# Quantizing gate and up weights ahead of the state scans, end states between the exponents, other fills

**Trace summary.** The page is one execution under the profiler, slowest core; times in us unless marked ns, Lnnn a source line. Parts: engine busy times, 40 slices in busy tenths (PEclk is TensorE's granted clock), DMA queues, the critical chain, the costliest instruction groups (busy, mean ns, idle before and its releaser), DMA issues.

```text
span 88.9 us, 1791 instructions; the slowest of 8 cores (88.2 to 88.9 us)
## 1 busy us (share of the span) xinstructions
PE 76.4 (86%) x642; PEld 63.5 (71%) x642; DVE 65.0 (73%) x150; ACT 51.7 (58%) x117; POOL 54.5 (61%) x71
## 2 busy tenths in 40 slices
PE   2999999999989779395899999999799968869940
PEld 2999887556857657274779998879599955469930
DVE  2465479599994899694999999995388752799521
ACT  0922186858689459979979887787421131244030
POOL 6249994000999997999999999900024791362050
PEclk9999999999999999999999999999999999999999
DMA  1997000000242705391000000000000000000002
GB/s 26 178 250 174 3 0 0 7 6 5 71 162 59 149 31 210 82 155 36 4 7 0 0 0 0 0 7 0 0 0 0 0 0 0 0 11 0 0 0 59
DMA packets 3805, 3.76 MB, mean 42 GB/s; under 512 B 506, under 2 KB 2772, under 8 KB 3796
## 3 DMA queue, kind: packets, MB, share of 16 engines
q1 hardware_dynamic: 3236, 3.17, 15.6%
q10 hardware_dynamic: 560, 0.48, 2.2%
HBM read 3.50 MB, written 0.15 MB: 41 GB/s over the span
## 4 chain that ended last, share of the span: by engine, by line
PE 52%; DVE 17%; POOL 10%; ACT 9%; issue 8%; POOLq 1%; DVEq 0%; ACTq 0%
PE bank L506 29%; DVE hs L899 7%; PE bank L590 6%; ACT bank L422 4%; PE bank L549 2%; PE bank L540 2%; ACT E L414 2%; PE bank L532 2%; POOL sc L347 2%; ACT hc L430 2%; POOL rs L342 2%; POOL sc L356 2%; POOL dB L321 1%; POOL E L219 1%; DVE E L219 1%
## 5 line engine op out<-in xcount | busy, mean ns | idle before, releaser
L506 PE MATMUL bank<-ident 128*128 128x128 f32 x204 | 29.9, 296 | 4.5 <-ACT hc L430 2.7
L506 PEld LDWEIGHTS bank<-ident 128*128 128x128 f32 x204 | 25.5, 153 | 8.2 <-ACT hc L430 4.6
L899 DVE TENSOR_TENSOR_SCAN hs<-bank,h0T,dB 128x256 f32<-128x256 f32 x32 | 21.8, 732 | 0.6 <-ACT bank L422 0.5
L321 POOL TENSOR_TENSOR dB<-du,Bbc 128x512 f32<-128x512 f32 x16 | 20.2, 1274 | 0.1
L422 ACT ACTIVATE bank<-delta,negA 128x256 f32<-128x256 f32 x32 | 13.9, 475 | 4.3 <-DVE hs L899 4.3
L219 POOL TENSOR_TENSOR E<-E,duT 128x512 f32<-128x512 f32 x8 | 10.2, 1271 | 0.7 <-ACT E L414 0.6
L506 PE MATMUL bank<-ident,hs 128*128 128x128 f32 x64 | 9.7, 274 | 0.6 <-DVE hs L899 0.6
L414 ACT ACTIVATE E<-bank 128x512 f32<-128x512 f32 x16 | 9.0, 596 | 2.1 <-PE bank L590 2.1
L506 PE MATMUL bank<-ident,hc 128*128 128x128 f32 x64 | 9.4, 273 | 0.0
L430 ACT ACTIVATE hc<-bank,Ct 128x256 f32<-128x256 f32 x21 | 8.8, 469 | 0.8 <-PE bank L506 0.8
L590 PE MATMUL bank<-diagA,rest 64*128 64x256 f32 x64 | 8.6, 399 | 0.3 <-ACT E L414 0.3
(11 more groups left out here) (156 smaller groups left out, 119.9 us busy)
## 6 DMA issues: line engine op xcount, KB each, us to landing
Bbc<-b_rows SPq DMA_DIRECT2D x7, 256.0 KB, 4.9
head<-in_head ACTq DMA_DIRECT2D x1, 320.0 KB, 5.1
Bbc<-b_rows SPq DMA_DIRECT2D x2, 128.0 KB, 4.6
wraw<-in_w_down SPq DMA_DIRECT2D x1, 176.0 KB, 4.4
xs<-in_x SPq DMA_DIRECT2D x1, 128.0 KB, 2.4
xs<-in_x ACTq DMA_DIRECT2D x1, 128.0 KB, 4.0
wraw<-in_w_gate SPq DMA_DIRECT2D x1, 128.0 KB, 4.0
wraw<-in_w_up SPq DMA_DIRECT2D x1, 128.0 KB, 3.9
```

What stands on the lines that cost most here:

```text
L321: nc.gpsimd.tensor_tensor(dB[:, state % HR], du1[:, :, :], row, ALU.mult).then_inc(S["dB_ready"], 1)
L506: return nc.tensor.matmul(out, src, ident[0:m, 0:m], start=start, stop=stop, is_transpose=True)
L899: nc.vector.tensor_tensor_scan(hs[:, state % HSR, dt], bank[DECAY[state % 2]][:, dt * W:(dt + 1) * W], dB[:, state % HR, dt], h0T[:, q, dt ...
```

**Timings so far.**

| | before |
|---|---|
| time, median of 3 runs | 90.73 us |
| profiled execution, its own time | 90.74 us |
| span of its slowest core, first to last instruction | 88.9 us |
| spans of the eight cores | 88.2 to 88.9 us |
| mean granted clock of the cores | 0.990 to 1.000 |
| TensorE busy | 76.4 us (86%) |
| VectorE busy | 65.0 us (73%) |
| GpSimd busy | 54.5 us (61%) |
| ScalarE busy | 51.7 us (58%) |
| first scan to last scan | 29.30 to 60.84 us |

**Computes.**

```python
# mamba: 256 inner channels, 16 states
delta = softplus(dt @ dt_w + dt_b);  A = -exp(A_log)
h[t] = exp(delta[t] * A) * h[t-1] + delta[t] * B[t] * u[t]     # per channel and state
y[t] = sum_n h[t, n] * C[t, n] + u[t] * D
...
def fp4_quant_dequant(x):                     # blocks of 16 along the last dim
    scale = jnp.maximum(jnp.max(jnp.abs(xb)) / 6.0, 1e-12)
    xn = xb / scale
    return GRID[searchsorted(MID, abs(xn))] * sign(xn) * scale
gate, up = x_q @ quant(w_gate).T, x_q @ quant(w_up).T          # w: 352 x 128
out = quant(silu(gate) * up) @ quant(w_down).T                 # w_down: 128 x 352
x = x + layernorm(out)
```

**Patch.** The early banks of exponents change so that two of them use bank 7, and the waits follow. Gate and up weights get maxima, quotients, rounding and scales ahead of the scans, through a new buffer `lifts`; the down weights get theirs inside the scans. The scale computations take three operands, with the floor from a constant tile. The weight load's one semaphore becomes three.

```diff
-WARM = (56, 12, 4, 14, 14)
+WARM = (56, 2, 4, 14, 2, 4)
...
         def gbank(b):
             early = b < EARLY and (b // 2) % 2 == 1
+            if b == EARLY - 2:
+                return TURNED[0]
             return (4 if early else 2) + b % 2
...  GpSimd
+            def quotients(part):
+                pool.wait_ge(S["wx_scaled"], part + 1)
+                nc.gpsimd.tensor_tensor(blocks(wraw[:, PART[part]]), blocks(wraw[:, PART[part]]), spread(recip_w[:, PBLK[part]]),
+                                        ALU.mult).then_inc(S["wx_ready"], 1)
+
+            def requantized(part):
+                pool.wait_ge(S["wr_ready"], part + 1)
+                nc.gpsimd.tensor_tensor(blocks(wt[:, PART[part]]), blocks(wt[:, PART[part]]), spread(sc_w[:, PBLK[part]]),
+                                        ALU.mult).then_inc(S["wq_ready"], 1)
+
+            quotients(0)
+            quotients(1)
             pool.wait_ge(S["mv1"], C + 1)
...
-            pool.wait_ge(S["wx_scaled"], 1)
-            for s in range(3):
-                nc.gpsimd.tensor_tensor(blocks(wraw[:, PART[s]]), blocks(wraw[:, PART[s]]), spread(recip_w[:, PBLK[s]]),
-                                        ALU.mult).then_inc(S["wx_ready"], 1)
+            pool.wait_ge(S["du1_ready"], 1)
+            requantized(0)
+            requantized(1)
...
-                if s in (6, 8, 10):
-                    part = (6, 8, 10).index(s)
-                    ...
+                if s == 4:
+                    quotients(2)
+                if s == 10:
+                    requantized(2)
...  ScalarE
+            def lifted(part):
+                act.wait_ge(S["wx_ready"], part + 1)
+                nc.scalar.activation(lifts[:, PART[part]], wraw[:, PART[part]], ACT.Abs, scale=MAGIC).then_inc(S["wM_ready"], 1)
+
             for c in range(C):
                 for dt in range(DT):
                     newest_tap(c, dt)
+            lifted(0)
             convolved(0, 0)
             convolved(0, 1)
             act.wait_ge(S["z_ready"], 1)
             nc.scalar.activation(flat(zs), bank[BANK["z"]][:, :], ACT.Silu).then_inc(S["zs_ready"], 1)
+            lifted(1)
...
-                    act.wait_ge(S["E_ready"], EARLY - 1 + state)
+                    act.wait_ge(S["E_ready"], 3 if state == 0 else EARLY)
...
-            for b in range(EARLY):
+            for b in range(EARLY - 2):
                 grown(b)
             ...
             decayed(0)
+            grown(EARLY - 2)
+            grown(EARLY - 1)
             decayed(1)
...
-                if s in (2, 4, 8):
-                    part = (2, 4, 8).index(s)
-                    ...
+                if s == 8:
+                    act.wait_ge(S["wx_ready"], 3)
+                    act.wait_ge(S["start_ready"], 3)
+                    nc.scalar.activation(bank[BANK["wM"]][:, 0:PART[2].stop - PART[2].start], wraw[:, PART[2]],
                                          ACT.Abs, scale=MAGIC).then_inc(S["wM_ready"], 1)
...  TensorE
             pe.wait_ge(S["E_ready"], 4)
+            pe.wait_ge(S["C_ready"], 1)
             exponents(3)
+            end_states(0)
             pe.wait_ge(S["E_ready"], 6)
             exponents(4)
-            end_states(0)
...
                 if state == 0:
-                    pe.wait_ge(S["C_ready"], 1)
+                    pe.wait_ge(S["E_ready"], EARLY - 1)
...
                 if s == 6:
-                    pe.wait_ge(S["wr_ready"], 2)
                     end_states(2)
...
             warm(Y, WARM[4])
             pe.wait_ge(S["sc2T_read"], C)
             for j in range(C):
+                if j == 1:
+                    warm(Y, WARM[5])
                 pe.wait_ge(S["low2_ready"], j + 1)
...  VectorE
+            def block_scales(part):
+                k = PBLK[part]
+                link(nc.vector.tensor_reduce(amax_w[:, k], blocks(wraw[:, PART[part]]), AX.X, ALU.max,
+                                             apply_absolute_value=True))
+                width = [P, k.stop - k.start]
+                link(nc.vector.scalar_tensor_tensor(recip_w[:, k], amax_w[:, k], NUDGE / 6.0, floors[:, 0:1].broadcast_to(width),
+                                                    ALU.mult, ALU.max))
+                nc.vector.reciprocal(recip_w[:, k], recip_w[:, k]).then_inc(S["wx_scaled"], 1)
+                nc.vector.scalar_tensor_tensor(sc_w[:, k], amax_w[:, k], 1.0 / 6.0, floors[:, 1:2].broadcast_to(width),
+                                               ALU.mult, ALU.max)
+
+            dve.wait_ge(S["floors_ready"], 1)
+            dve.wait_ge(S["rest_zeroed"], 1)
+            dve.wait_ge(S["wg_in"], 16 * 2)
+            block_scales(0)
             ...                                      # hT, both chunks
+            dve.wait_ge(S["wu_in"], 16 * 2)
+            block_scales(1)
             older_taps(0)
             older_taps(1)
+            def raised(part, big): ...               # wt = max(big, FLOOR) + wraw
+            def lowered(part, big): ...              # wt = max(big, FLOOR) - wt, reversed
+            dve.wait_ge(S["wM_ready"], 1)
+            raised(0, lifts[:, PART[0]])
+            lowered(0, lifts[:, PART[0]])
             ...                                      # Bt from bank 7
-            nc.vector.tensor_reduce(amax_w[:, 0:PBLK[1].stop], blocks(wraw[:, 0:PART[1].stop]), AX.X, ALU.max,
-                                    apply_absolute_value=True)
+            dve.wait_ge(S["wM_ready"], 2)
+            raised(1, lifts[:, PART[1]])
             ...                                      # xdbl, rest, du0
-            link(nc.vector.tensor_reduce(amax_w[:, PBLK[2]], ...))
-            link(nc.vector.tensor_scalar(recip_w[:, :], amax_w[:, :], NUDGE / 6.0, LEAST * NUDGE, ALU.mult, ALU.max))
-            nc.vector.reciprocal(recip_w[:, :], recip_w[:, :]).then_inc(S["wx_scaled"], 1)
-            nc.vector.tensor_scalar(sc_w[:, :], amax_w[:, :], 1.0 / 6.0, LEAST, ALU.mult, ALU.max)
+            lowered(1, lifts[:, PART[1]])
...
-                if state in (3, 5, 9):
-                    part = (3, 5, 9).index(state)
-                    ...
+                if state == 3:
+                    dve.wait_ge(S["wd_in"], 16)
+                    block_scales(2)
+                if state == 9:
+                    dve.wait_ge(S["wM_ready"], 3)
+                    raised(2, bank[BANK["wM"]][:, 0:PART[2].stop - PART[2].start])
+                    lowered(2, bank[BANK["wM"]][:, 0:PART[2].stop - PART[2].start])
```

More of the change, by code:

```diff
@@ L107, in program @@
         halves = sb("halves", [P, 4])
+        floors = sb("floors", [P, 2])
         var5 = sb("var5", [P, C])
@@ L111, in program @@
         wt = sb("wt", [P, WW])
+        lifts = sb("lifts", [P, 2 * NF * DM])
         amax_w, recip_w, sc_w = sb("amax_w", [P, WB]), sb("recip_w", [P, WB]), sb("sc_w", [P, WB])
@@ L159, in program @@
         amax2, recip2, sc2 = sb("amax2", [P, C, HB]), sb("recip2", [P, C, HB]), sb("sc2", [P, C, F])
-        names = ("cols_in head_in mix_in outw_in row_in dtw_in w_in out_done const_ready times_ready centre_ready epsr_ready ones_row rest_zeroed mask_zeroed "
+        names = ("cols_in head_in mix_in outw_in row_in dtw_in wg_in wu_in wd_in out_done const_ready times_ready floors_ready centre_ready epsr_ready ones_row rest_zeroed mask_zeroed "
                  "a_exp a_ready mask_ready diagA_ready diag_ready link_v link_g mv1 rs1 rs1_kept hn_ready hnT_ready "
@@ L167, in program @@
                  "dA_ready dB_ready scan_done hT2_ready hc_act hc_vec hc_used "
-                 "wx_scaled wx_ready wM_ready wr_ready wq_ready wT_ready wT_read "
+                 "wx_scaled wx_ready wM_ready wh_ready wr_ready wq_ready wT_ready wT_read "
                  "yg_ready oT_ready oTe_ready oc_ready outsr_ready ot_ready y2s_ready y3_ready r_ready "
@@ L232, in _ @@
                 sp.dma_start(wraw[:, o:o + (NF - 1) * DM].rearrange("p (i d) -> p i d", d=DM),
-                             w[0:full, :].rearrange("(i p) d -> p i d", p=P)).then_inc(S["w_in"], 16)
-                sp.dma_start(wraw[0:F - full, o + (NF - 1) * DM:o + NF * DM], w[full:F, :]).then_inc(S["w_in"], 16)
-            sp.dma_start(wraw[:, 2 * NF * DM:], w_down).then_inc(S["w_in"], 16)
+                             w[0:full, :].rearrange("(i p) d -> p i d", p=P)).then_inc(S[("wg_in", "wu_in")[s]], 16)
+                sp.dma_start(wraw[0:F - full, o + (NF - 1) * DM:o + NF * DM], w[full:F, :]).then_inc(S[("wg_in", "wu_in")[s]], 16)
+            sp.dma_start(wraw[:, 2 * NF * DM:], w_down).then_inc(S["wd_in"], 16)
             sp.dma_start(outw, mix_d[:, DT * NX + DM:].rearrange("p (k n) -> p k n", n=DM)).then_inc(S["outw_in"], 16)
@@ L267, in _ @@
             nc.gpsimd.memset(times[:, 1:2], (LEAST * NUDGE) ** 2).then_inc(S["times_ready"], 1)
+            nc.gpsimd.memset(floors[:, 0:1], LEAST * NUDGE)
+            nc.gpsimd.memset(floors[:, 1:2], LEAST).then_inc(S["floors_ready"], 1)
             nc.gpsimd.memset(halves[:, 0:3], -0.5)
```

(35 more changed lines are left out.)

**Outcome.** Change in run time: +1.8%.

The changed kernel takes 92.47 us (median of four runs, 92.41 to 92.52) against 90.77 us before (90.73 to 91.0): a ratio of 1.0182, interval 1.0163 to 1.0201. Forecast were 87.9 us and a faster kernel. It is 1.7 us slower. Some executions of a program on all eight cores run longer, with one die at a lower clock; the times compared here are free of that, save for two of the four of the experiment with two operands (92.25 and 92.26 us), whose undisturbed ones took 91.98 and 92.39 us.

The account below looks back on a forecast made before the run. Four engines hand the state scans to each other, and GpSimd, working there without a pause, limits the gain inside them. 90.73 - 1.5 + 0.2 - 0.9 - 0.75 = 87.8 us, called 87.9 with small losses; range 86.7 to 89.5.

Parts of the forecast that it names:

- The new work ahead fits holes of VectorE; I charge 0.2 us for what doesn't fit.: Ahead of the scans: the added work fits VectorE's holes, and what doesn't fit costs 0.2 us.
- The clock falls in the tail, through fewer fills: In the tail: TensorE with fewer fills drops its granted clock; part of the case for about 91.3 us, slower 0.06.
- the way to a slower kernel: Quotients and scales push convolution or step sizes back 1.5 us, GpSimd's chain follows, tail clock drops: about 91.3 us; slower 0.06.
- End states between the exponents, scan 0 some 1.3 us earlier: Before the scans: end states 0 go between exponent strips 3 and 4 on TensorE; scan 0 near 27.9 us, 1.3 us earlier.
- Two quantizations leave the scans for some 0.2 us: Inside the scans: two of three quantizations leave VectorE, mostly not gained; scans end 1.5 us earlier, including 1.3 from the start.
- Shorter fills in the tail, 0.9 and 0.75 us: In the tail: the fills outlast the data TensorE's transposes need; fewer fills return about 0.9 us and another 0.75 us.
- The first term: In the tail: floor subtraction ends at 72.64 us, transposed at 73.64 behind twelve fills; with two, about 0.9 us return.
- The second term: In the tail: scales are copied by 81.77 us but the next transposes start at 82.56; another 0.75 us returns.

Follow-up runs that it names:

- order and fills alone: Kernel before plus end states between the exponents, with their banks and waits, and the tail's new fills; weight quantization stays where it was: 89.38 us, ratio 0.9829.

**Why the prediction was wrong.**

The main cause: the new scale computation for the gate weights stands ahead of hT on VectorE (hT is what TensorE's input projections read). It met GpSimd's 3.62 us `diagA` instruction and stood still until that had ended: an instruction that takes 0.18 us took 3.04. TensorE, waiting for hT, idled 2.4 us and then ran its eight projections mostly at half clock, 3.38 us instead of 1.91. With `diagA` moved behind the quotients, and nothing else changed, the kernel took 88.55 us, 2.6% less than the kernel before on that chip (90.98), where the changed kernel had taken 92.47 us, 1.8% more than its own (90.77). The Trainium skill, SBUF — State Buffer, section "Who interferes with whom", says that VectorE's second pair of SBUF ports is GpSimd's only one, that whoever issues first holds it for the whole instruction while the other fully blocks, and that a VectorE instruction with two SBUF inputs, or a tensor_scalar in a two-port mode, takes part in this. By that rule, the trace agrees: both forms tried, with a second tile in SBUF and without, ended within 0.04 us of the end of `diagA`. That the shared thing is this pair of ports, no run here shows by itself.

- **"The new work ahead fits holes of VectorE; I charge 0.2 us for what doesn't fit."** This step failed. As sums of durations it was right: with `diagA` out of the way hT started at 10.02 us on the slowest core, against 9.72 before. It took the instruction's time as the engine's alone and never asked what GpSimd was doing in that hole. `diagA` lay across the whole of it in the trace of before (8.16 to 11.78 us). Charged 0.2 us, the step and what followed from it cost 4.5 us in the profiles up to the send of b_rows, from which the scans' inputs are built. 2.9 of them are the stall (3.04 - 0.18) and 0.3 what truly didn't fit, with an input that came later on that core. The other 1.4 came in the stage from hT on: it took 10.72 us with the lower clock, and 9.03 on the one core of the same execution that kept its clock.
- **The clock falls in the tail, through fewer fills** (named as a part of the way to a slower kernel). In the tail it stayed at 1.00 as long as TensorE had work. It fell behind the stall. With 26 fills instead of 6 ahead of the projections, the stall nearly unchanged, the kernel took 90.91 us instead of 92.47: about 1.6 us of the loss. That way to 91.3 us had the right parts, a convolution pushed back and a lower clock, but gave them too little weight, blamed the amount of work and not a stall, and put the clock's fall in the wrong place.
- **End states between the exponents, scan 0 some 1.3 us earlier.** The stage from the send of b_rows to scan 0 did go from 10.24 to 8.91 us, 1.33 less. But the reordering isn't all of it: in the kernel with order and fills alone the stage took 9.29 us, 0.95 less, and the rest came only together with the moved quantization. With `diagA` behind the quotients it took 9.44 us on six of eight cores, so that cure costs up to 0.5 us here.
- **Two quantizations leave the scans for some 0.2 us.** The direction was right, the size too small: the scans went from 31.54 to 30.82 us, 0.72 less. And this although the four instructions for the scales of the down weights took 2.2 us (39.27 to 41.47) and not the 1.1 that was charged, as two of them stalled as well (0.44 and 0.99 us for instructions of 0.18 and 0.12). In a kernel with order and fills alone the scans took 31.64 us, with the moved quantization and no stall ahead 30.81. The step had taken GpSimd's products for states 11 and 12, done at 52.75 us, as the limit. State 11's, the first of the pair, was done near 51.5 us, and VectorE scanned it only at 52.65: GpSimd had more slack than its chain suggests.
- **Shorter fills in the tail, 0.9 and 0.75 us.** Of these 1.65 us 0.68 came. The first term, ten fills fewer ahead of the transposes of the quantized input, came as 0.8 at hfT (that input, transposed and scaled), which followed yg (the gated scan output) after 10.58 us instead of 11.39. Of that 0.36 us went again between hfT and the hidden product, 2.27 us instead of 1.91. The fills didn't do that: the kernel with order and fills alone took 1.90 us there, and all four kernels with the moved quantization, the changed one among them, 2.27. How that reaches so far into the tail stays open. The second term was mis-sized: 0.23 us came, from the hidden product to the last output. The first half's transposes did come early, but those of the second half wait for its own floor subtraction (ended 84.21 us) and for the four new fills, up to 84.66. The down product stands behind both halves in TensorE's order. It takes the later half to set a wait, and I took the earlier.

Together the parts that aren't the stall gain 2.4 us (90.98 - 88.55) of the 2.8 forecast (90.73 - 87.9), but in another split: the scans gave more than forecast and the tail 1 us less. That the sum comes so near is in part luck.

**What to carry to other kernels.**

Before an instruction of VectorE is put into a hole, look at what GpSimd runs across that hole: a small instruction between SBUF tiles can inherit the whole length of GpSimd's. The sign is an instruction far longer than its sibling of the same line, ending as one of GpSimd's ends, and no list of waits shows it. Here the cure was the order on GpSimd (88.55 us); another form of the small instruction changed nothing (92.26 us). And where TensorE waits for such a hole, fills can guard its clock: 20 more were worth about 1.6 us here while the stall itself stayed.

**What the runs showed of the hardware.**

- Not every instruction of VectorE collides with GpSimd's. During `diagA` the block maximum (a reduction from SBUF) took its usual 0.55 us, and in the kernel before hT, which reads PSUM and one SBUF tile, its usual 0.49. The scans, with decay factors in PSUM, took 0.73 us each beside GpSimd's products all the time. A reciprocal from SBUF to SBUF took its usual 0.29 us while GpSimd's product for the scans ran (40.16 to 41.44 us), and the scale computation right behind it stalled on the same product. The scale computations from SBUF to SBUF stalled, with a second tile and without. In the section named above the Trainium skill says that on trn2 a reduction never contends and that a tensor_scalar can; by that, the trace agrees on both (0.55 us for the reduction, 3.03 us for the two-operand scale computation).
- How long TensorE idles doesn't alone decide on its clock. In the changed kernel it stayed up after 1.24 us and fell on the seven other cores after 2.13 to 2.41 us. In the kernel whose scale computation has two operands, one core idled 2.39 us and did its eight projections in 2.01 us, and another after 2.14 us took 2.73.
- The stall's length differs from core to core, by when the scale computation's turn comes and when `diagA` starts: 1.40 to 3.04 us over the eight cores of one execution. The time of the kernel is that of its slowest core, and there it was 3.04.
